# Selective scan with its side work spread anew over the units: gates one unit earlier, softplus split into more pieces, B diagonals on GpSimd

**Profile.** How to read it: one execution, slowest core, us unless ns; L and a number is a source line. 1 busy time by engine, 2 the same in 40 slices (tenths; PEclk the granted TensorE clock), 3 DMA queues, 4 the chain that set the end, 5 groups by cost and what they waited for, 6 DMA issues and landing times. The chain is left out here.

```text
span 4209.1 us, 125390 instructions
## 1 busy us (share of the span) xinstructions
PE 3690.9 (88%) x52170; PEld 1666.0 (40%) x52170; DVE 3403.1 (81%) x3645; ACT 2605.1 (62%) x3855; POOL 1670.6 (40%) x1054
## 2 busy tenths in 40 slices
PE   6888989798898978888389999899998999989997
PEld 3545454454545445455232323323233232332422
DVE  5788888788897888887589787897878978789786
ACT  4655546465554646465149587595875958759588
POOL 4767767676776767667320100201002010020100
PEclk8999999899999989999699999999999999999999
DMA  3434334353443435334150501405014050240500
GB/s 106 118 103 120 104 93 117 101 129 103 110 115 93 118 100 130 90 95 112 63 78 2 81 22 29 74 2 81 22 31 72 2 81 22 31 72 2 82 11 11
DMA packets 145135, 308.01 MB, mean 73 GB/s; under 512 B 24456, under 2 KB 64016, under 8 KB 144336
## 3 DMA queue, kind: packets, MB, share of 16 engines
q1 hardware_dynamic: 144592, 299.94, 32.2%
HBM read 230.66 MB, written 35.13 MB: 63 GB/s over the span
## 5 line engine op out<-in xcount | busy, mean ns | idle before, releaser
L348 POOL TENSOR_TENSOR z<-z,c_rep 128x1024 f32<-128x1024 f32 x512 | 1358.7, 2664 | 608.6 <-DVE z L815 601.9
L1361 ACT ACTIVATE probs<-ps,e_scale 128x512 f32<-128x512 f32 x2048 | 1275.4, 682 | 240.9 <-PE ps L1159 215.2
L815 DVE TENSOR_TENSOR_SCAN z<-dA,ps 128x1024 f32<-128x1024 f32 x512 | 1157.0, 2277 | 325.4 <-PE ps L406 199.9
L1486 DVE TENSOR_REDUCE neg_max<-ps 128x1 f32<-128x1024 f32 x1024 | 1223.0, 1220 | 127.4 <-PE ps L1142 122.3
L671 ACT ACTIVATE dA<-rep,a_rep 128x1024 f32<-128x1024 f32 x512 | 578.4, 1145 | 606.4 <-DVE z L815 604.4
L1159 PE MATMUL ps<-q_st,k_st 50*128 50x512 f16 x2048 | 724.9, 398 | 84.9 <-ACT probs L1361 39.4
L1142 PE MATMUL ps<-k_st,q_st 48*128 48x512 f16 x2048 | 698.0, 398 | 18.1 <-issue 14.1
L406 PEld LDWEIGHTS ps<-diag,u_t 64*64 64x64 f32 x32768 | 535.3, 137 | 412.9 <-issue 412.8
L406 PE MATMUL ps<-diag,u_t 64*64 64x64 f32 x32768 | 596.7, 224 | 108.9 <-DVE z L815 83.7
L1172 PE MATMUL ps<-probs,v_h 128*32 128x256 f32 x8192 | 658.8, 396 | 0.0
L1128 POOL COPY v_h<-v_all 128x80 f32 (+1 forms) x256 | 62.0, 244 | 1412.5 <-PE ps L1172 1412.5
(11 more groups left out here) (189 smaller groups left out, 3176.5 us busy)
## 6 DMA issues: line engine op xcount, KB each, us to landing
c_rep<-c_scratch SPq DMA_DIRECT2D x512, 256.0 KB, 4.3
rep<-delta SPq DMA_DIRECT2D x128, 256.0 KB, 4.4
q_st<-qk_halves SPq DMA_DIRECT2D x192, 128.0 KB, 10.2
k_st<-qk_halves SPq DMA_DIRECT2D x192, 128.0 KB, 10.8
qk_halves<-qk_parts SPq DMA_DIRECT2D x32, 512.0 KB, 10.1
x_nat<-in_x SPq DMA_DIRECT2D x9, 1024.0 KB, 8.7
x_rows<-x_nat SPq DMA_DIRECT2D x9, 1024.0 KB, 7.3
xT<-in_xT SPq DMA_DIRECT2D x8, 1024.0 KB, 4.9
```

The lines of the kernel that those rows point to most:

```text
L348: pool.tensor_tensor(z[:, k % ZR, :], z[:, k % ZR, :], c_rep[:, slot, :], ALU.mult).then_inc(s_zc, 1)
L815: dve.tensor_tensor_scan(z[:, k % ZR, :], dA[:, k % AR, :], pair(1 + k % 2), 0.0, ALU.mult, ALU.add).then_inc(s_z, 1)
L1361: act.activation(probs[:, kt, half * HALF:(half + 1) * HALF], ps[:, 4 + half, :], ACT.Exp, scale=e_scale[:, h:h + 1]).then_inc(s_p, 1)
L1486: dve.tensor_reduce(neg_max[:, qt:qt + 1], pair(qt % 2), AX.X, ALU.max, negate=True).then_inc(s_mx, 1)
```

**Timings so far.**

| | before |
|---|---|
| time, median of 3 runs | 4214.2 us (4208.68 to 4222.07) |
| the profiled execution's own time | 4210.9 us |
| its span | 4209.1 us |
| first and last scan | 66.7 and 1999.6 us |
| PE busy | 3690.9 us (88%) |
| DVE busy | 3403.1 us (81%) |
| ACT busy | 2605.1 us (62%) |
| POOL busy | 1670.6 us (40%) |
| mean granted TensorE clock | 0.94 |

**Computes.**

```python
x = _layernorm(x + _L0_attn_ref(x, ...))     # the Mamba mixer, where the change acts
x = _layernorm(x + _L0_ffn_ref(x, ...))      # attention and experts, untouched

def _L0_attn_ref(...):                       # x: 8 batches x 1024 steps x 256
    hs_res = hidden_states @ w_in.T
    hs, res = (hs_res[..., :d_in], hs_res[..., d_in:])          # d_in = 512
    xc = conv_general_dilated(hs turned, w_conv, causal, 4 taps, per channel)
    hs = silu(xc)
    A = -exp(A_log)                                             # 512 x 16
    x_dbl = hs @ w_xproj.T
    dt, Bm, Cm = (x_dbl[..., :64], x_dbl[..., 64:80], x_dbl[..., 80:])
    delta = softplus(dt @ w_dt.T + b_dt)
    dA = exp(einsum('bld,dn->bldn', delta, A))
    dBx = einsum('bld,bln->bldn', delta * hs, Bm)
    z_t = dA_t * z_(t-1) + dBx_t ;  y_t = einsum('bdn,bn->bd', z_t, C_t)
    y = (y + hs * D) * silu(res)
    return y @ w_out.T
```

**Modification.** The diagonals of B are built by GpSimd instead of VectorE for all batches but the first. The gate (s_res times Y) of channels 0 to 2 goes behind unit 20, 36 and 51 instead of 21, 37 and 53, that of channels 3 behind unit 4 of the next batch instead of 5. Softplus is split: the error and the max part are merged before the logarithm is needed, into `sp_e`, and only one addition remains behind it; for the next batch's first channels this goes behind units 60 and 61 instead of 63. The first tap of the convolution of the next batch moves from VectorE to ScalarE. The other side work of TensorE, ScalarE and SyncE gets new units.

GpSimd:

```diff
@@ -338,7 +340,16 @@
                         if j < KC - 1:
                             pool.wait_ge(s_cvp, 2 * j)
 
-            def units(b):
+            def make_diag(c, part):
+
+                pool.wait_ge(s_bc, c + 1)
+                first, last = part * 4, (part + 1) * 4
+                turned = b_t[:, :].rearrange("p (i n) -> p i n", n=NS)
+                pool.tensor_tensor(diag[:, :, first:last, :],
+                                   eye[:, :].unsqueeze(1).unsqueeze(1).broadcast_to([P, NI, 4, TB]),
+                                   turned[:, :, first:last].unsqueeze(3).broadcast_to([P, NI, 4, TB]), ALU.mult).then_inc(s_dg, 1)
+
+            def units(b, more):
                 for k in range(U):
                     i = b * U + k
                     pool.wait_ge(s_z, i + (SZ + 1))
@@ -346,10 +357,18 @@
                     if k % QN == 0:
                         pool.wait_ge(s_cr[slot], b * (GR // CR * QS * 16) + (k // QN // CR + 1) * (QS * 16))
                     pool.tensor_tensor(z[:, k % ZR, :], z[:, k % ZR, :], c_rep[:, slot, :], ALU.mult).then_inc(s_zc, 1)
+                    if k == 7 and b:
+                        make_diag(b, 3)
+                    if k == 59 and more:
+                        make_diag(b + 1, 0)
+                    if k == 61 and more:
+                        make_diag(b + 1, 1)
+                    if k == 63 and more:
+                        make_diag(b + 1, 2)
...
```

TensorE (cut: the ends and a piece of the middle of its list of units):

```diff
@@ -477,66 +496,85 @@
                         add(late // GR, late % GR)
                     if k == 0:
                         dt_proj(1)
-                    if k == 7:
+                    if k == 8:
                         turn_u(b, 1, XP)
-                    if k == 9:
+                    if k == 10:
                         pe.wait_ge(s_ut, b * M + 2)
                         pe.wait_ge(s_wo, (b + 1) * 16)
-                    if 9 <= k < 17:
-                        out_proj(b, k - 9)
-                    if k in (17, 18):
-                        pe.wait_ge(s_r, b * 4 + (3 + k - 17))
-                        if k == 17:
-                            pe.wait_ge(s_xt, (b + 1) * 16)
-                        res_proj(b, 0, k - 17)
+                        out_proj(b, 0)
+                    if k == 11:
+                        out_proj(b, 1)
+                        out_proj(b, 2)
+                    if k == 13:
+                        out_proj(b, 3)
+                    if k == 15:
+                        out_proj(b, 4)
+                    if k == 16:
+                        out_proj(b, 5)
+                        out_proj(b, 6)
+                    if k == 17:
+                        out_proj(b, 7)
...
                     if k == 26:
+                        res_proj(b, 1, 1)
+                    if k == 28:
+                        pe.wait_ge(s_sr, b * M + 2)
                         turn_u(b, 2, XP)
-                    if k == 28:
-                        pe.wait_ge(s_ut, b * M + 3)
-                    if k in (28, 29):
-                        res_proj(b, 1, k - 28)
                     if k == 32:
-                        pe.wait_ge(s_sr, b * M + 2)
+                        res_proj(b, 2, 0)
+                    if k == 35:
+                        res_proj(b, 2, 1)
+                    if k == 36:
+                        pe.wait_ge(s_sr, b * M + 3)
                         dt_proj(3)
...
-                    if k in (58, 59) and more:
-                        if k == 58:
-                            pe.wait_ge(s_sr, b * M + 4)
-                        for m in (2 * (k - 58), 2 * (k - 58) + 1):
-                            x_proj(c, m, m)
-                    if k == 61 and more:
+                    if k in (44, 45) and more:
+                        in_proj(w_hs, x_next, 1, 6, k - 44, s_ih)
+                    if k == 46 and more:
+                        pe.wait_ge(s_he, RAW * (b * M + 2))
+                    if k in (46, 47) and more:
+                        in_proj(w_hs, x_next, 2, 6, k - 46, s_ih)
+                    if k == 49 and more:
+                        pe.wait_ge(s_he, RAW * (b * M + 3))
+                    if k in (49, 50) and more:
+                        in_proj(w_hs, x_next, 3, 6, k - 49, s_ih)
+                    if k == 52 and more:
+                        pe.wait_ge(s_he, RAW * (b * M + 4))
+                    if k in (52, 53):
+                        res_proj(b, 3, k - 52)
+                    if k == 56 and more:
+                        pe.wait_ge(s_sr, b * M + 4)
+                        x_proj(c, 0, 0)
+                        x_proj(c, 1, 1)
+                    if k == 57 and more:
+                        x_proj(c, 2, 2)
+                    if k == 58 and more:
+                        x_proj(c, 3, 3)
+                    if k == 59 and more:
                         pe.wait_ge(s_xd, c + 1)
                         turn_b(7)
                         dt_half(0, 6, 0)
...
```

ScalarE (cut):

```diff
 
                 at = b * M + (m + 1)
+                if m == 0 and b:
+                    act.wait_ge(s_hs, (b + 1) * M)
                 act.wait_ge(s_dt, at)
                 act.activation(sp_e[:, :], pair(XP if at > 1 else IN), ACT.Abs).then_inc(s_abs, 1)
                 act.wait_ge(s_abs, at)
                 act.activation(sp_e[:, :], sp_e[:, :], ACT.Exp, scale=-1.0).then_inc(s_exp, 1)
                 act.wait_ge(s_exp, at)
                 act.activation(sp_w[:, :], sp_e[:, :], ACT.Identity, bias=one_col[:, :]).then_inc(s_one, 1)
+
+            def softplus_log(b, m):
+
+                at = b * M + (m + 1)
                 act.wait_ge(s_one, at)
                 last = at - 2
                 if last >= 0:
                     for j in range(QN):
                         act.wait_ge(s_rep[last % 2 * QN + j], (last // 2 + 1) * (QS * 16))
...
                     act.wait_ge(s_kd, (c - 1) * M + (m - 1))
+                if m == M - 1:
+                    for j in range(QN):
+                        act.wait_ge(s_rep[QN + j], c * (2 * QS * 16))
                 act.activation(raw[m % 2], pair(XP), ACT.Copy).then_inc(s_he, 1)
+                act.activation(delta[:, :] if m == M - 1 else hs[:, m, :], pair(XP), ACT.Copy,
+                               scale=w_conv[:, m, PAD:PAD + 1]).then_inc(s_he, 1)
 
             def hs_silu(c, m):
...
-                    if k == 3:
+                    if k == 2:
                         softplus(b, 1)
-                    if k == 10:
+                    if k == 8:
+                        softplus_log(b, 1)
+                    if k == 9:
                         take_u(b, 1)
...
+                    if k == 28:
                         inv_std(b)
-                    if 25 <= k < 29:
-                        ln_out(b, 2 * (k - 25), 2 * (k - 25) + 2)
+                        ln_out(b, 0, 2)
                     if k == 29:
+                        res_silu(b, 1)
+                    if k == 32:
+                        ln_out(b, 2, 4)
                         take_u(b, 2)
-                    if k == 32:
-                        res_silu(b, 1)
+                    if k == 34:
...
-                    if k == 58:
+                    if k == 55:
                         res_silu(b, 3)
-                        if more:
-                            for m2 in range(M):
-                                hs_silu(c, m2)
+                    if k == 56 and more:
+                        hs_silu(c, 0)
+                        hs_silu(c, 1)
+                        hs_silu(c, 2)
+                    if k == 57 and more:
+                        hs_silu(c, 3)
                     if k == 61 and more:
                         take_x_dbl(c)
-                    if k == 63 and more:
+                    if k == 62 and more:
                         take_b(c, 7)
                         softplus(c, 0)
+                    if k == 63 and more:
+                        softplus_log(c, 0)
                         take_u(c, 0)
```

VectorE (cut):

```diff
-                at = ((c - 1) * M + m) * (KC - 1)
-                if back == 0:
-                    dve.wait_ge(s_he, (c - 1) * M + (m + 2))
-                    if m == M - 1:
-                        for j in range(QN):
-                            dve.wait_ge(s_rep[QN + j], c * (2 * QS * 16))
-                    dve.tensor_scalar(to, raw[m % 2], weight, None, ALU.mult).then_inc(s_kv, 1)
+                at = ((c - 1) * M + m) * (KC - 2)
+                if back == 1:
+                    dve.wait_ge(s_he, RAW * ((c - 1) * M + (m + 1)))
                 else:
-                    dve.wait_ge(s_kv, at + back)
-                    dve.scalar_tensor_tensor(out=to[:, back:T], in0=raw[m % 2][:, 0:T - back], scalar=weight, in1=to[:, back:T],
-                                             op0=ALU.mult, op1=ALU.add).then_inc(s_kv if back < KC - 1 else s_kd, 1)
-
-            def softplus(b, m, stage):
+                    dve.wait_ge(s_kv, at + (back - 1))
```

(220 more changed lines are left out.)

26 lines of the change are left out of this document (18 added, 8 removed).

**Estimate beforehand.** The prediction took TensorE and VectorE, coupled through the dBx pairs, to pace the Mamba phase. Gates 50, batch ends 50 and remaining stalls 15 us sum to about 115 us gained: 4100 us, range 4045 to 4165.

**Effect.** Run time went down by 3.6%.

The changed kernel takes 4063.3 us (4056.89 to 4067.47), against 4217.4 us of the kernel before on the same chip (the median of four runs): ratio 0.9636, interval 0.9614 to 0.9657, a gain of 154 us. The profiled execution took 4063.7 us. The first scan still starts at 66 us; the last one starts at 1847.9 us instead of 1999.6 us, so the whole gain lies in the Mamba phase.

A forecast was written before the change was run, and what follows sets the result against it.

The forecast's parts named there:

- the main mechanism: Mamba phase: the new order removes part of TensorE's some 30 us of idle time a batch, about 15 us a batch.
- The gates: First matmuls of the next channels: gates one or two units earlier remove nearly all 68.6 us of waits, about 50 us.
- The end of a batch: TensorE's 9.57 us wait for the transpose's input: some 7 us of each of seven go, about 50 us.
- the diagonals leave VectorE and their time is gained: VectorE: 28 diagonals of 2279 ns go, 9 us a batch, most of it counted already in the batch-end piece.
- The rest of the new order: Remaining idle time, stalls of VectorE behind projections packed onto TensorE: 15 us allowed for what the new units change.
- shuffled: Stalls of VectorE behind projections packed onto TensorE are rearranged by the new units, with 15 us allowed.
- The first tap on ScalarE: Convolution: 28 first taps leave VectorE, helping it fall to about 190 us a batch; ScalarE gets 28 copies.
- The strongest way to the slower side: Batch end: GpSimd's diagonals hold back z buffers and first dBx; 18 us a batch lost, about 4240 us; slower 0.08.

**Why the forecast held, and which of its terms were off.**

The forecast was 4100 us (4045 to 4165), a gain of 115 us on 4214 us; the gain measured was 154 us, to 4063.3 us. The side was right, and so was the main mechanism, less idle time of TensorE. The sum was a quarter too small: two of its terms were too low, and the third, near in size, came about in part by another way than the one forecast.

**The main cause** is idle time of TensorE inside the Mamba phase, which ran at TensorE's pace. Between the first and the last scan that idle time fell from 250.3 to 145.6 us. A second share came with it: the same matmuls took 46.4 us less, at a mean granted clock of 0.96 instead of 0.93. The largest part that was tried by itself is the gate: put one or two units earlier in the kernel before, with nothing else changed, it gave 69 us; put back in the kernel after, it cost 55 us.

**The gates were put at about 50 us, from 68.6 us of waits.** That was right in kind and a little low. The step left out the matmuls behind the wait: the matmuls that wait for the gate (hs times D, `ps<-hs,d_diag`) took 873 ns before and 676 ns after, 23 us in all. Behind a wait of 2.04 us four of them took 2.81 us at a granted clock of 0.68; without the wait four took 1.98 us at 1.00. On the other side some waiting came back elsewhere: with the gates alone moved, the wait ahead of the D matmuls fell by 59 us (68.6 to 9.7) and TensorE's idle time in all by 42 us.

**The end of a batch was put at 7 us each, 50 us, from the 9.57 us wait and the 6.69 us of diagonals.** TensorE's transposes of the u product (delta times hs) had to wait there. The wait fell much less than forecast: at the seven batch ends from 9.4 to 6.7 us each, 19 us in all. (The 79.9 us that the forecast gave for these waits hold one of 14.2 us ahead of the first scan, which stays.) With the softplus put back behind unit 63 in one piece in the kernel after, the time was 4095.8 us, so the split is worth 32 us there, beside GpSimd's diagonals. The wait at a batch end was then 12.3 us, longer than before the change, so what the split gains on the kernel before may be less. With the diagonals put back on VectorE the time was 4075.0 us, so their move gives 12 us, which is not clear of noise. The 44 us together are near the 50 us, but not by the way that was forecast, so that is luck. The step that failed is "the diagonals leave VectorE and their time is gained". They had taken 64 us of VectorE (28 of 2.28 us), yet put back there they made it busy only 36 us longer, since VectorE no longer had to wait for them on GpSimd. The u products show it: 38.6 us in all before, 96.4 us after, 73.3 us with the diagonals back on VectorE. The 35 us that stay come from another step that the forecast left out: the new order puts the u product directly behind the delta addition, as the second operation behind a scan, where it waits for GpSimd's multiplication. The later steps of the convolution, more of which now stand second behind a scan, grew as well, from 128.2 us in all to 156.5 us. So VectorE did not fall to 190 us a batch as forecast, but stayed at 203.

**The rest of the new order was put at 15 us.** This was the largest miss. With gates, softplus, diagonals and first tap all undone, and the taps on VectorE behind scans of their own, the remaining order gave 66 us (4145.2 us); with each tap right ahead of another step behind the same scan it gave only 9 us (4207.0 us). The forecast called the idle time of VectorE behind packed projections "shuffled". It fell from 325 to 199 us in the run of 4145.2 us, but also to 197 us in that of 4207.0 us, where VectorE's own operations had grown by 109 us instead of 62 us and took the gain back. TensorE's idle time, which went with the gain, was 206.0 us in the first and 248.7 us in the second, against 250.3 us before. How the 66 us split among the output projection in two groups, the earlier residual-branch projections and the other moves was not tried; from the kernel before to the run of 4145.2 us, units 0 to 36 came out about 10 us a batch shorter (medians of the times from scan to scan), and from unit 37 on 2 us of that were given back.

**The first tap on ScalarE** stood in the forecast as relief of VectorE only. Its worth depends on where it would stand: 18 us with the taps on VectorE behind scans of their own, 70 us with them ahead of another operation behind the same scan, where that operation waited for GpSimd's multiplication to end (3.26 us instead of 1.25 us). In the first of these runs three other steps were moved too, so the 18 us are not the taps' alone.

**The terms don't add up singly.** Undone one at a time, gates, softplus, diagonals and tap cost 55, 32, 12 and 18 us, 117 us together; undone all at once they cost 82 us. Why they overlap was not taken apart. Nor does a wait bound what its removal is worth: the 59 us of waits for the gate were worth 69 us, and 45 us more of waits for the transpose's input, from the softplus put back, cost 32 us.

**The strongest way to the slower side**, GpSimd's long diagonals holding back the z buffers and the first dBx, did not come: the waits of the matmuls that add z times C into Y for GpSimd stayed at 2.7 us, and no matmul of dBx stood for a diagonal. GpSimd's harm came by another way, by holding up VectorE's operations. Its diagonals took 3.87 us in the mean, not the 4.6 us estimated, and it was busy 9 us a batch longer (171.5 to 180.1 us) instead of 19.

**What to carry to other kernels.**

When one engine works 87% of a phase and waits in short pieces, start with the wait that needs only a renumbering. Here the waits that were moved were worth between 0.7 and 1.2 of their length (45 us cost 32, 59 us gave 69), the slower work behind them included.

When VectorE and GpSimd are both released by the same event, count VectorE's operations behind that event. Here the first started 0.16 us ahead of GpSimd and ran undisturbed; the second, where it worked from SBUF alone, waited for GpSimd to end (a convolution step took 3.26 us instead of 1.25 us). An operation with an input in PSUM is the one to try as the second: scan, gate and max part of softplus did not wait.

Before calling a moved operation worthless or costly, undo it in two positions.

**What the runs showed of the hardware.**

VectorE and GpSimd exclude each other, by whole instructions, for some operations only. The scan (dA in SBUF, dBx in PSUM) took 2.25 to 2.29 us at all 512 places, the gate (s_res in SBUF, Y in PSUM) 1.19 to 1.22 us and the max part of softplus (projection in PSUM) 1.19 to 1.23 us, with GpSimd multiplying or not. The u product and the convolution steps, which read two SBUF tensors, took 1.22 to 1.25 us when they started first and 3.26 or 4.52 us when GpSimd had, in the two cases shown ending 1.1 us after GpSimd's instruction; GpSimd's multiplication in turn took 2.37 us in the median and up to 3.37 us. The Trainium skill, "SBUF — State Buffer", section "Who interferes with whom", says the same: a VectorE instruction with two SBUF inputs contends with a GpSimd instruction that reads SBUF, whoever issues first holds the shared ports for the whole instruction, and one with at most one SBUF input, outside VectorE's two-port modes, doesn't contend. By that rule, the traces agree in each of these cases. Not every operation with one SBUF input escapes, though: the first tap, `tensor_scalar` with one SBUF input, took 0.72 us undisturbed and 2.85 us as the second operation behind a scan, in the run with each first tap put back on VectorE right ahead of the second:

```profile
L812 DVE TENSOR_SCALAR hs<-sp_w,w_conv x7: 720/722/724, 223.3 to 1630.5; 128x1024 f32<-128x1024 f32 x7
L812 DVE TENSOR_SCALAR delta<-sp_w,w_conv x7: 2847/2855/2861, 259.4 to 1666.6; 128x1024 f32<-128x1024 f32 x7
```

TensorE's granted clock was lower behind its waits. Around the end of a batch, before and after:

```profile
1031.00:1041.00 10.00, 0.42 (x28) 0.29 (x17) 9.93 (x7) 2.16 (x2) 5.62 (x2) 0.68 0.04 8
1041.00:1053.00 12.00, 11.84 (x216) 6.50 (x220) 10.97 (x5) 9.81 (x10) 3.04 (x2) 0.84 0.74 171
```

```profile
732.00:739.00 7.00, 0.32 (x23) 0.18 (x13) 6.86 (x4) 0.00 (x0) 5.99 (x2) 0.55 0.48 109
739.00:752.00 13.00, 12.87 (x286) 7.68 (x288) 9.95 (x6) 10.54 (x10) 10.65 (x5) 0.85 0.41 107
```

The clock is at its lower level, 1.2 GHz, for part of the wait and of the work behind it (0.84 and 0.85 in the 12 and 13 us that follow). The eight transposes behind the wait of 9.57 us, and eight in the same batch that did not wait:

```profile
1040.94:1042.91 1.97, 1.97 (x10) 1.64 (x12) 1.97 (x1) 0.00 (x0) 0.00 (x0) 0.50 0.97 200
1074.97:1076.06 1.09, 1.09 (x15) 0.93 (x12) 0.96 (x1) 0.00 (x0) 0.00 (x0) 1.00 0.00 0
```

From first to last scan the granted clock was 0.93 before and 0.96 after, and the matmuls took 1682.7 and 1636.2 us. The Trainium skill, "TensorE: Matmul & The Clock Gate", section "HAM oscillation — how this bites in real kernels", tells of waits between pieces of work that throttle the engine, so that the next piece starts slow; the trace agrees, with 1.97 us at 0.50 behind the wait and 1.09 us at 1.00 without one. A wait of 2.04 us was followed by slow work too: four D matmuls took 2.81 us at 0.68, and 1.98 us at 1.00 without it. That the waits cost twice, in idle time and in slower work, is seen over the phase; how the 46.4 us split among single waits was not measured.
